# DMA transposes in place of TensorE transposes for weight stripes and nine batch passes of x

**Profile.** One profiled execution on the slowest core, in us unless ns is written; L12 is line 12 of the kernel. 1 busy time (PEld: TensorE's weight loads), 2 busy tenths in 40 slices (PEclk: granted clock), 3 DMA queues, 4 the chain that ended last, 5 costly groups with the idle time before them and its releaser, 6 DMA issues.

```text
span 942.9 us, 11505 instructions
## 1 busy us (share of the span) xinstructions
PE 895.1 (95%) x4260; PEld 441.4 (47%) x4260; DVE 552.3 (59%) x877; ACT 491.2 (52%) x638; POOL 355.2 (38%) x219
## 2 busy tenths in 40 slices
PE   7999999979998999689997999898999999999996
PEld 4556444435444444334554555444544444444442
DVE  1477778887776798477554876577841311131145
ACT  4678778736974778357633445498840122022110
POOL 0555445644544746245572200368740111022000
PEclk9999999989999999989998999999999999999998
DMA  9941700010000110101010000010000001000111
GB/s 350 417 198 50 280 0 32 31 34 31 1 31 0 62 61 32 62 0 32 1 32 1 1 1 1 1 31 1 1 0 1 1 1 45 1 1 0 45 46 46
DMA packets 9992, 46.24 MB, mean 49 GB/s; under 512 B 1488, under 2 KB 2256, under 8 KB 7120
## 3 DMA queue, kind: packets, MB, share of 16 engines
q1 hardware_dynamic: 9360, 44.46, 12.3%
q10 hardware_dynamic: 576, 1.05, 0.3%
HBM read 41.31 MB, written 4.19 MB: 48 GB/s over the span
## 4 chain that ended last, share of the span: by engine, by line
PE 71%; DVE 11%; issue 5%; DVEq 4%; POOL 4%; ACT 3%; DMA 2%; SPq 0%; ACTq 0%; POOLq 0%
PE bank L979 16%; PE bank L970 15%; PE bank L1097 12%; PE bank L1044 8%; PE bank L856 5%; DVEq L1302 3%; PE bank L908 3%; PE bank L931 3%; PE bank L868 2%; PE bank L889 2%; DVE big L1301 2%; PE bank L935 1%; PE bank L900 1%; DMA big<-gate_T_in 1%; DVE sring L1285 1%
## 5 line engine op out<-in xcount | busy, mean ns | idle before, releaser
L970 PE MATMUL bank<-x_reg,big 128*128 128x512 f16 x1040 | 243.0, 380 | 0.0
L979 PE MATMUL bank<-x_reg,big 128*128 128x512 f16 x1040 | 242.1, 379 | 0.0
L1285 DVE SCALAR_TENSOR_TENSOR sring<-bank,u_sc,sring 128x512 f32<-128x512 f32 x108 | 80.2, 743 | 152.1 <-PE bank L979 137.1
L491 POOL TENSOR_TENSOR attn<-sring,attn 128x512 f16<-128x512 f32 x64 | 96.8, 1513 | 175.8 <-ACT attn L678 175.1
L970 PEld LDWEIGHTS bank<-x_reg,big 128*128 128x128 fp8e4 (+1 forms) x1040 | 102.2, 98 | 123.3 <-issue 6.1
L979 PEld LDWEIGHTS bank<-x_reg,big 128*128 128x128 fp8e4 (+1 forms) x1040 | 101.8, 98 | 116.4
L670 ACT ACTIVATE sring<-bank,g_sc 128x512 f32<-128x512 f32 x108 | 73.6, 682 | 149.3 <-PE bank L970 148.9
L1044 PE MATMUL bank<-big,attn 128*128 128x512 fp8e4 x512 | 125.8, 391 | 18.9 <-DVE attn L1378 18.9
L554 POOL TENSOR_TENSOR attn<-sring,attn 128x512 f16<-128x512 f32 x24 | 32.6, 1358 | 153.0 <-ACT attn L694 153.0
L1044 PEld LDWEIGHTS bank<-big,attn 128*128 128x128 f16 x512 | 50.8, 100 | 77.3 <-DVE attn L1378 20.4
L1301 DVE TENSOR_TENSOR big<-big,attn 128x1408 f32<-128x1408 f32 x42 | 77.5, 1846 | 0.3
(11 more groups left out here) (146 smaller groups left out, 1085.4 us busy)
## 6 DMA issues: line engine op xcount, KB each, us to landing
big<-w_in SPq DMA_DIRECT2D x24, 704.0 KB, 4.1
big<-gate_T_in SPq DMA_DIRECT2D x4, 1024.0 KB, 12.5
big<-up_T_in SPq DMA_DIRECT2D x4, 1024.0 KB, 22.2
x_nat<-x_nat_in SPq DMA_DIRECT2D x4, 1024.0 KB, 22.7
big<-down_T_in SPq DMA_DIRECT2D x4, 1024.0 KB, 20.0
x_reg<-x_T_in SPq DMA_DIRECT2D x3, 1024.0 KB, 19.8
out<-x_nat SPq DMA_DIRECT2D x3, 1024.0 KB, 3.9
x_reg<-x_T_in ACTq DMA_DIRECT2D x4, 256.0 KB, 5.9
```

Source lines behind the costliest of these rows:

```text
L491: pool.tensor_tensor(lring[:, n % 4, :], sring[:, n % 2, :], hring[:, n % 4, :], ALU.subtract).then_inc(ff[0].lo, 1)
L970: m = pe.matmul(gate_ps(n)[:, :], w, x, start=(i == 0), stop=(i == len(ops[0]) - 1))
L979: m = pe.matmul(up_ps(n)[:, :], w, x, start=(i == 0), stop=(i == len(ops[1]) - 1))
L1285: STT(out=sring[:, n % 2, :], in0=up_ps(n)[:, :], scalar=sc, in1=sring[:, n % 2, :], op0=ALU.mult, op1=ALU.mult).then_inc(f.h, 1)
```

**Timings so far.**

| | us |
|---|---|
| median of 3 runs | 945.67 |
| lowest to highest | 944.52 to 946.47 |
| the profiled execution's own time | 944.7 |
| its span in the profile | 942.9 |
| TensorE busy | 895.1 (95%) |
| VectorE busy | 552.3 (59%) |
| ScalarE busy | 491.2 (52%) |
| GpSimd busy | 355.2 (38%) |

**Reference program.**

```python
def _bitlinear(x, w, scale):
    w_abs = jnp.abs(w)
    thr = jnp.mean(w_abs) * THRESH_FACTOR
    wq = jnp.sign(w) * (w_abs > thr).astype(w.dtype)
    return jnp.einsum('bsd,od->bso', x, wq * scale)
# layer 0: out = _bitlinear(silu(_bitlinear(x, gate_w, gate_scale)) * _bitlinear(x, up_w, up_scale), down_w, down_scale)
def nf4_quant_dequant(w):
    flat = w.reshape(-1, BLOCKSIZE)
    absmax = jnp.max(jnp.abs(flat), axis=1, keepdims=True)
    normalized = flat / jnp.where(absmax == 0, 1.0, absmax)
    idx = jnp.searchsorted(bounds, normalized)
    return (NF4_CODE[idx] * absmax).reshape(shape)
# layer 1: h = silu(x @ dq1.T) * (x @ dq2.T); out = h @ dq3.T, dq of w1, w2 (1376 x 512) and w3 (512 x 1376)
x = _layernorm(x + _L0_attn_ref(x, ...))
x = _layernorm(x + _L0_ffn_ref(x, ...))
x = _layernorm(x + _L1_attn_ref(x, ...))
x = _layernorm(x + _L1_ffn_ref(x, ...))
```

**Patch.** A normalized x tile, or a finished stripe, is now split in SBUF: ScalarE writes its upper fp16 half to a staging buffer, VectorE the lower half beside it. SyncE then issues one transposing DMA for each half, SBUF to SBUF, into the place where the products read it. This holds for all twelve stripes and for nine passes of x over a batch; the three passes of x inside the attention stages stay on TensorE. Two single maxima over rows and the row scales, formerly part of the transposed groups, become TensorE products of their own. The scaling of a batch's down sums is four products in a row into x's free half buffers; the additions to x follow in the next two tiles. The ring of halves of the hidden tile has three places instead of four, the last three stripes' steps are spread over 13 tiles instead of 14, the second layer's `wo` and `bo` are loaded after the last x pass of the first feed-forward, and in the first q and k products of the kernel the loops of part and of `kt` are exchanged.

```diff
-CUM1 = [... max(0, NQ * STRIPES1 * (n - 3) // 14)) for n in range(N1)]
+CUM1 = [... max(0, NQ * STRIPES1 * (n - 3) // 13)) for n in range(N1)]
...
+X_AT = [(0, 3, 1), (0, 9, 2), (0, 20, 3), (0, 27, 4), (0, 43, 5), (0, 58, 6), (1, 3, 9), (1, 8, 10), (1, 23, 11)]
+X_TILES = {(phase, n + t): (TT * k + t, i, t) for k, (phase, n, i) in enumerate(X_AT) for t in range(TT)}
+W_AT = {(0, n + 3) if (phase, s < NSTR) == (0, True) else (1, 2) if phase == 0 else (1, n + 2): s
+        for s, (phase, n) in enumerate(DONE_AT)}
...
 # SyncE
+            def transpose_x(e, b, t):
+                for half, dst in zip(x_st(e), (xh[b], xl[b])):
+                    sp.dma_start(dst[:, :, t * P:(t + 1) * P], half, transpose=True).then_inc(s_xt[e % 2], 16)
+            def transpose_stripe(s):
+                if s < NSTR:
+                    for half, dst in zip(w_st[0], (w12h, w12l)):
+                        sp.dma_start(dst[:, s * NT1:(s + 1) * NT1, :], half, transpose=True).then_inc(s_wt, 16)
+                else:
...
+                    for half, dst in zip(w_st[1], (w3h, w3l)):
+                        sp.dma_start(dst[:, :, c * P:(c + 1) * P], half[:, at0:at0 + STRIPE], transpose=True).then_inc(s_wt, 16)
+            for n in range(2, N0):
+                next_stripe(0, n)
+                transposes(0, n)
...
+            wait_xt(sp, X_NUM[6])
+            sp.dma_start(bo_bc, io["bo"][1]).then_inc(s_bo1, 16)
+            sp.dma_start(wo, io["wo"][1]).then_inc(s_wo1, 16)
...
 # ScalarE
-            def t_hi_x(i, b, kt):
-                act.wait_ge(t_mm, i + 1)
-                act.activation(xh[b][:, kt, :], t_ps[:, :], ACT.Copy, scale=XSCALE).then_inc(t_hi, 1)
+            def upper(phase, n):
+                if (phase, n) in X_TILES:
+                    e, i, t = X_TILES[phase, n]
+                    act.wait_ge(ln, 4 * (i + 1))
+                    wait(act, s_xt[e % 2], 32 * (e // 2))
+                    act.activation(x_st(e)[0], x_tile(i % B, t), ACT.Copy, scale=XSCALE).then_inc(x_hi_st, 1)
+                if (phase, n) in W_AT:
+                    s = W_AT[phase, n]
...
+                    act.wait_ge(nf.dq, s + 1)
+                    wait(act, s_wt, 32 * s)
+                    act.activation(w_st[phase][0][:, 0:STRIPE], nacc[s % 2], ACT.Copy).then_inc(w_hi_st, 1)
...
 # TensorE
-            def t_weights(i, s, g):
-                s0, ns = GROUPS[g]
-                t_free(i)
-                pe.wait_ge(nf.dq, s + 1)
-                for k in range(ns):
-                    m = pe.transpose(t_ps[:, k * P:(k + 1) * P], nacc[s % 2][:, (s0 + k) * P:(s0 + k + 1) * P], idf[:, :])
...
-            def t_x_group(i, number, kt):
-                t_free(i)
-                pe.wait_ge(ln, 4 * (number + 1))
-                transpose_x(number % B, kt, t_ps, t_mm)
...
             def ffn0():
                 for n in range(2, N0):
-                    gate_up(0, n, lambda: t_groups(0, n, 0))
-                    t_groups(0, n, 1)
+                    gate_up(0, n)
+                    if n in MAXROW_AT:
+                        max_row(MAXROW_AT.index(n))
                     down0(n - 2)
...
-            def w3_groups(c):
...
             def ffn1():
                 for n in range(2, N1):
-                    gate_up(1, n, (lambda: w3_groups(W3_AT[n])) if n in W3_AT else None)
-                    t_groups(1, n, 1)
+                    gate_up(1, n)
+                    if n == ROWS_AT:
+                        scale_rows()
...
 # VectorE
+            def lower(phase, n):
+                if (phase, n) in X_TILES:
+                    e, i, t = X_TILES[phase, n]
+                    dve.wait_ge(x_hi_st, e + 1)
+                    hi, lo = x_st(e)
+                    STT(out=lo, in0=x_tile(i % B, t), scalar=XSCALE, in1=hi, op0=ALU.mult, op1=ALU.subtract).then_inc(x_lo_st, 1)
+                if (phase, n) in W_AT:
+                    s = W_AT[phase, n]
+                    dve.wait_ge(w_hi_st, s + 1)
+                    hi, lo = (half[:, 0:STRIPE] for half in w_st[phase])
+                    TTo(lo, nacc[s % 2], hi, ALU.subtract).then_inc(w_lo_st, 1)
...
-            def add_y(b):
-
+            def scale_y(b):
                 dve.wait_ge(ff[0].d_mm, NT0 * (b + 1))
                 for t in range(TT):
-                    TTo(xs[b], Y[t][:, :], sc_bc[:, :], ALU.mult).then_inc(ff[0].y_rd, 1)
-                    dve.drain()
-                    TTo(x_tile(b, t), x_tile(b, t), xs[b], ALU.add)
-                    dve.drain()
+                    TTo(xs[b][:, t * H:(t + 1) * H], Y[t][:, :], sc_bc[:, :], ALU.mult).then_inc(ff[0].y_rd, 1)
+                dve.drain()
+            def add_x(b, tiles):
+                for t in tiles:
+                    TTo(x_tile(b, t), x_tile(b, t), xs[b][:, t * H:(t + 1) * H], ALU.add)
+                dve.drain()
...
             for n in range(2, N0):
                 b, j = divmod(n, NT0)
-                t_lo_groups(0, n, 0)
                 silu_up(0, n)
                 if b >= 1 and j == 1:
-                    add_y(b - 1)
-                which = steps_at(0, n - 1)
-                steps(which[:1])
-                t_lo_groups(0, n, 1)
-                steps(which[1:])
+                    scale_y(b - 1)
+                if b >= 1 and j in (2, 3):
+                    add_x(b - 1, (2 * j - 4, 2 * j - 3))
+                lower(0, n - 1)
+                steps(steps_at(0, n - 1))
```

More of the change, by code:

```diff
@@ L83 @@
 CUM0 = [sum(i <= n for i in ONE_STEP + TWO_STEPS) for n in range(N0)]
-CUM1 = [NQ * STRIPES0 + min(NQ * STRIPES1, max(0, NQ * STRIPES1 * (n - 3) // 14)) for n in range(N1)]
+CUM1 = [NQ * STRIPES0 + min(NQ * STRIPES1, max(0, NQ * STRIPES1 * (n - 3) // 13)) for n in range(N1)]
 assert CUM0[-1] == NQ * STRIPES0
@@ L101 @@
 DONE_AT = [tile_of(NQ * s + NQ - 1) for s in range(12)]
[L102 to L118, removed]
+X_AT = [(0, 3, 1), (0, 9, 2), (0, 20, 3), (0, 27, 4), (0, 43, 5), (0, 58, 6), (1, 3, 9), (1, 8, 10), (1, 23, 11)]
+X_NUM = {i: k for k, (_, _, i) in enumerate(X_AT)}
+X_TILES = {(phase, n + t): (TT * k + t, i, t) for k, (phase, n, i) in enumerate(X_AT) for t in range(TT)}
+W_AT = {(0, n + 3) if (phase, s < NSTR) == (0, True) else (1, 2) if phase == 0 else (1, n + 2): s
+        for s, (phase, n) in enumerate(DONE_AT)}
+ROWS_AT = 14
+MAXROW_AT = (20, 27)
+MAX_AT = {3: 1, 5: 2, 7: 3, 8: 7, 10: 4, 11: 5, 13: 6}
+MAX3_AT = {38: 0, 42: 1, 46: 2, 50: 3}
+AM3_AT = (35, 39, 43, 47)
 RC_COUNT = {s: i + 1 for i, s in enumerate([0] + list(MAX_AT.values()) + [NSTR + c for c in MAX3_AT.values()])}
-def groups_at(phase, n, place):
-    return [(i, g) for i, g in enumerate(T_PLAN) if g[:3] == (phase, n, place)]
 def build(nc, io):
@@ L201, in build, with x_st @@
         t_pool = [view(attn, 1760, 352, U8), view(attn, 6144, 352, U8)]
+        w_st = [[view(attn, 3648, 704, F16), view(attn, 4352, 704, F16)],
+                [view(x_reg, 6144, 720, F16), view(x_reg, 6864, 720, F16)]]
+        def x_st(e):
+            reg, at = (x_reg, 2048) if e >= TT * X_NUM[11] else (w_reg, 1536)
+            at += 512 * (e % 2)
+            return view(reg, at, 256, F16), view(reg, at + 256, 256, F16)
         w3h = view(big, 0, 2816, F16).rearrange("p (k f) -> p k f", k=NT1)
@@ L210, in build @@
         pT = view(attn, 4608, 2048).rearrange("p (t q) -> p t q", t=TT)
-        hring = view(attn, 2560, 1024, F16).rearrange("p (s f) -> p s f", s=4)
-        lring = view(attn, 3584, 1024, F16).rearrange("p (s f) -> p s f", s=4)
-        xs = [view(attn, 4608, 512)] * (B - 1) + [view(big, 0, 512)]
+        hring = [view(attn, at, 256, F16) for at in (2624, 2368, 2112)]
+        lring = [view(attn, 2880 + 256 * i, 256, F16) for i in range(3)]
+        xs = [view(x_reg, 2048 * b, 2048) for b in range(B)]
         wraw1 = view(big, 15872, 1536)
@@ L295, in build @@
         v_sc0 = sem("v_sc0")
-        v_end = sem("v_end")
         v_wsc = sem("v_wsc")
@@ L310, in build @@
         ln_last = sem("ln_last")
-        t_mm = sem("t_mm")
-        t_hi = sem("t_hi")
-        t_lo = sem("t_lo")
+        t_max = sem("t_max")
+        v_max = sem("v_max")
+        r_mm, r_hi, r_lo = sem("r_mm"), sem("r_hi"), sem("r_lo")
+        x_hi_st, x_lo_st = sem("x_hi_st"), sem("x_lo_st")
+        s_xt = [sem("s_xt0"), sem("s_xt1")]
+        w_hi_st, w_lo_st, s_wt = sem("w_hi_st"), sem("w_lo_st"), sem("s_wt")
         class AttnSems:
@@ L369, in x_batch, with wait_xt @@
             return x_nat[:, b * TT * H:(b + 1) * TT * H]
+        def wait_xt(eng, k):
+            for m in range(2):
+                eng.wait_ge(s_xt[m], 16 * TT * (k + 1))
         block = ctx.enter_context(nc.Block())
@@ L434, in _, with transposes, next_stripe @@
             sp.dma_start(amx[0], io["w12n"][7]).then_inc(s_amx[0], 16)
-            sp.wait_ge(at[0].y_rd, B * TT)
-            sp.dma_start(wo, io["wo"][1]).then_inc(s_wo1, 16)
-            sp.dma_start(bo_bc, io["bo"][1]).then_inc(s_bo1, 16)
+            def transpose_x(e, b, t):
```

(185 more changed lines are left out.)

86 lines of the change are left out of this document (14 added, 72 removed).

**After the run.** The kernel now needs 3.9% less time.

| | before | after |
|---|---|---|
| median, us | 945.41 | 907.78 |
| lowest to highest | 944.52 to 946.47 | 906.81 to 910.0 |
| the profiled execution's own time | 944.7 | 906.81 |
| its span | 942.9 | 905.0 |

The ratio is 0.9605, 95% interval 0.9585 to 0.9625: faster by 37.6 us. The sum of 911 us was close, but its terms were not where it put them.

What follows compares the result with a forecast made beforehand. The prediction took TensorE, busy 895 of 943 us, to bound the kernel where the change acts. 945.7 - 30 (transposes) - 13 (batch sums) + 8 (waits for VectorE) gave about 911 us, range 896 to 932.

Steps and rivals of the forecast that it cites:

- The transposes: Both feed-forward stages: 276 transposes leaving TensorE save 30 us, about 20 us in the first stage, 10 us in the second.
- the forecast's 0.109 us each: Price of one transpose on TensorE, taken from sixteen that advance the chain by 1.75 us.
- The sums: Three batch boundaries: sums scaled in one go shorten the down product's 18.9 us of waits for VectorE, credited 13 us.
- VectorE's give-back: With TensorE quicker, more tiles wait for VectorE, whose work stays about the same; 8 us taken off the gain.
- The strongest way to a slower kernel: First feed-forward: 64 serial DMA transposes at 8 us take 512 us against 372, time near 1,085 us; slower given 0.12.

**Why the prediction was right in its sum and wrong in its terms.**

The forecast was 945.7 - 30 - 13 + 8 = 911 us: 30 us for 276 transposes off TensorE, 13 us for the batch sums scaled in one go, 8 us given back to a busy VectorE. Measured were 907.8 us, 37.6 us less than before. The DMA transposes are not the main cause of that. Two other edits together took the old kernel, TensorE still transposing, from 944.2 to 920.6 us: the batch sums scaled without the additions between them (12.7 us alone) and a weight load that VectorE no longer waits for (9.2 us alone). The transposes and all smaller parts of the change made the other 12.9 us.

**The transposes: 30 us forecast, 13 us measured.** TensorE did lose the work: the 184 transposes that left the first feed-forward are 20.1 us at the forecast's 0.109 us each. But there TensorE's waits rose by 6.1 us, from 6.9 to 13.0 us, and that stage fell by 14.5 us. In the second feed-forward 92 transposes or 10 us bought nothing: it took 141.2 us with them and 142.2 without. TensorE's waits there rose from 6.9 to 13.2 us, and its busy time fell by 5.3 us only, since its granted clock fell from 1.00 to 0.96 and the products after a long wait ran slower. The step that failed is counting TensorE's time as the stage's time wherever TensorE was busy. It was the limit only with the transposes in it: without them a tile of the second feed-forward is 24 products in 5.18 us, and ScalarE and VectorE, which work in program order, need more than that in some tiles. A stretch of the timeline after the change (start us, us, engine, line):

```profile
590.27 0.63 ACT L751 ACTIVATE attn<-sring 128x512 f16<-128x512 f32 x1 [2.03 <-DVE sring L1298]
...
590.81 0.61 ACT L670 ACTIVATE w_reg<-x_nat 128x512 f16<-128x512 f32 x1
...
591.33 1.36 ACT L692 ACTIVATE attn<-big 128x1408 uint8<-128x1408 f32 x1
592.60 1.36 ACT L701 ACTIVATE big<-big 128x1408 bf16<-128x1408 f32 x1
...
593.87 2.92 ACT L661 ACTIVATE x_nat<-x_nat,nv 128x512 f32<-128x512 f32 x4
...
596.69 0.67 ACT L723 ACTIVATE sring<-bank,g_sc 128x512 f32<-128x512 f32 x1
...
597.41 5.30 PE L1027 MATMUL bank<-x_reg,big 128*128 128x512 f16 x12 [4.35 <-ACT sring L723]
```

ScalarE first waits 2.03 us for VectorE's product with up; shortly before, VectorE had spent 3.96 us on a step that takes 1.62 us alone, beside an instruction of GpSimd (last section). Then, before the next SiLU, come the upper half of the hidden tile, an upper half of x, two dequantization steps and four normalizations, 6.4 us in all; the up product waits 4.35 us for the bank that SiLU reads, and its twelve products then take 5.30 us instead of 2.75, at the lower clock. The runs that show the dequantization steps as the cause: with those of the last three stripes cut to 128 of 1408 columns on all three engines the changed kernel took 889.8 us, 17.9 less, while the same cut with TensorE still transposing saved 2.2 us. Between those two kernels the transposes are worth 28.6 us (3.4 of them a wait for row scales whose place moved too), near the forecast of 30. So the price of a transpose was about right; the question left out was which engine comes next. Which of the three engines it is, tile by tile, was read from the trace only, and no run isolates why the first feed-forward gave 14.5 of its 20.1 us.

**The sums: 13 us forecast, 13 to 15 measured, by a partly wrong way.** The changed sums alone brought the old kernel from 944.2 to 931.5 us, and undoing them in the changed kernel cost 14.9 us. But the forecast took the 13 us from the 18.9 us that the down product waits for VectorE in the first feed-forward. Most of the longest of those waits, 11.1 us, was not the chain of products and additions: VectorE stood 10.6 us for a load of weights issued too late, with the scaling queued behind, and without that load's delay the wait was 2.2 us. And 5 us of the gain lie in the second attention, where the additions of the last batch used to stand ahead of the score maxima and made the q products wait 5.3 us; no term of the sum had that.

**What the sum did not have: the late load, 9.2 us.** Taking the maxima of one weight part two tiles later, nothing else, brought the old kernel from 944.2 to 935.0 us. The change takes these maxima at that later tile too. The prediction read the releaser that the profile names, VectorE, and did not ask what VectorE had waited for.

**VectorE's give-back: 8 us forecast.** It came and was larger: 17 us, the 30 forecast less the 13 measured for the transposes (about 6 in the first feed-forward and 11 in the second). Waits for ScalarE's SiLU and slower products are part of it beside VectorE. VectorE's own work grew in the first feed-forward, from 276.2 to 299.5 us, where the forecast had it unchanged.

**The strongest way to a slower kernel**, as the prediction saw it, was DMA transposes of 8 us each, one after another. They land in 2.5 us (x) and 3.8 us (stripes), and no product waited for one.

So the forecast owes its closeness to luck, to errors that cancelled: the transposes gave 17 us less than the term for them, the give-back term took 8 of that, and a load that the prediction did not see gave 9.

**What to carry to other kernels.**

When work leaves the busiest engine, price the stage by the engine that comes next there, tile by tile and in its program order: 10 us left TensorE in a stage where ScalarE took 6.4 us up to the next SiLU in a tile in which TensorE has 5.2 us of products, and none of it was saved. Follow a long wait past the engine that the profile names: of the 11.1 us wait for VectorE 8.9 us were VectorE's wait for a DMA, and two tiles of schedule were worth 9.2 us. Where an engine queues work that can wait, here additions, ahead of work that another engine waits for, look whether it can go behind: here that was worth 13 to 15 us.

**What the runs showed of the hardware.**

The lower halves of x are made from SBUF now instead of from PSUM. VectorE's groups, before and after:

```profile
L1262 DVE SCALAR_TENSOR_TENSOR x_reg<-bank,x_reg 128x512 f16<-128x512 f32 x36 | 24.9, 692 | 6.0 <-ACT x_reg L616 2.8
...
L1301 DVE TENSOR_TENSOR big<-big,attn 128x1408 f32<-128x1408 f32 x42 | 77.5, 1846 | 0.3
```

```profile
L1310 DVE TENSOR_TENSOR big<-big,attn 128x1408 f32<-128x1408 f32 x42 | 89.3, 2126 | 0.8
...
L1280 DVE SCALAR_TENSOR_TENSOR w_reg<-x_nat,w_reg 128x512 f16<-128x512 f32 x32 | 32.1, 1004 | 0.0
```

The mean of one rose from 692 to 1004 ns, though one that nothing hinders takes 0.68 us in the timeline, and the steps that did not change rose from 1846 to 2126 ns. Where an instruction of GpSimd was already running, VectorE's took long; where VectorE's began first or GpSimd was idle, it was short, beside a transposing DMA too:

```profile
582.49 2.86 POOL L551 TENSOR_TENSOR big<-big,rc 128x1408 f32<-128x1408 f32 x1
...
582.86 3.96 DVE L1310 TENSOR_TENSOR big<-big,w_reg 128x1408 f32<-128x1408 f32 x1
...
598.12 0.68 DVE L1280 SCALAR_TENSOR_TENSOR w_reg<-x_nat,w_reg 128x512 f16<-128x512 f32 x1
...
598.72 1.62 DVE L1310 TENSOR_TENSOR big<-big,w_reg 128x1408 f32<-128x1408 f32 x1
598.84 2.50 SPq L447 DMA_TRANSPOSE x_reg<-w_reg  x2
```

The whole trace of after bears this out. Of the 74 steps of L1310 that its timeline lists one by one, the 37 that began with no GpSimd instruction running took 1.61 to 1.63 us each; the other 37 took 1.67 to 3.96 us and ended 1.46 to 1.49 us after GpSimd's instruction did, as if they had stood until it was done. Before, 25 of the 36 lower halves that read PSUM began while GpSimd was running, and all 36 took 0.69 us.

This is read from the traces; no run isolated it. The Trainium skill's page "SBUF — State Buffer", section "Who interferes with whom", says that a VectorE instruction with two SBUF inputs contends with a GpSimd instruction that reads SBUF, and that one with at most one SBUF input does not, outside the modes that use two ports. By that rule the move from PSUM to SBUF sources brought x's halves into the contention, and the trace agrees: 692 ns before, 1004 ns after.
